# Cutting the first loads of a graph-attention kernel into six transfers, with block 0's passes first

### What is the reference?

```python
q = query @ Wq.T + bq
k = key @ Wk.T + bk
v = value @ Wv.T + bv
scores = jnp.einsum('nd,md->nm', q, k) / scale
adj_scores = scores * adj_matrix
adj_scores = jnp.where(jnp.abs(adj_scores) < 1e-05, -1000000000.0, adj_scores)
prob = jax.nn.softmax(adj_scores, axis=-1)
x = jnp.einsum('nm,md->nd', prob, v)
return x @ Wm.T + bm
# the result: _layernorm(x + that), N = 4096 rows of D = 512
```

### What was edited?

`FRONT` counts columns of float32 in each partition, so 640 is 320 KB. The first transfer now ends after x0 and one block of Wq0, the second brings the other three blocks, the third x1 and the left half of Wq1, the fourth the right half of Wq1; slices 2 and 3 still come in one transfer each. The warming matmuls behind the noise go from 9 to 7. TensorE takes all three passes of block 0 first, then those of block 1, and in slice 1 it finishes more of the left half before it asks for the right. ScalarE and VectorE make the parts in the order that fits.

```diff
-WARM_FLAT, WARM_UP = 2, 9
+WARM_FLAT, WARM_UP = 2, 7
-FRONT = (768, 768, 512, 1024, 1024)
+FRONT = (640, 384, 768, 256, 1024, 1024)
...
             high_high(0, 0)
+            pe.wait_ge(wq_lo_first, 1)
+            high_low(0, 0)
+            pe.wait_ge(xt_lo, 1)
+            low_high(0, 0)
             pe.wait_ge(wq_second, 1)
             high_high(0, 1)
+            low_high(0, 1)
             pe.wait_ge(wq_lo_left, 1)
-            high_low(0, 0)
             high_low(0, 1)
-            pe.wait_ge(xt_lo, 1)
-            low_high(0, 0)
-            low_high(0, 1)
             pe.wait_ge(wq_right, 1)
...
             high_high(1, 0)
             high_high(1, 1)
-            pe.wait_ge(next_right, 1)
-            high_high(1, 2)
-            high_high(1, 3)
             pe.wait_ge(xt_lo, 2)
-            for o in range(C):
-                low_high(1, o)
+            low_high(1, 0)
+            low_high(1, 1)
             pe.wait_ge(wq_lo_left, 2)
             high_low(1, 0)
             high_low(1, 1)
+            pe.wait_ge(next_right, 1)
+            for o in (2, 3):
+                high_high(1, o)
+                low_high(1, o)
...
-            round_x_left(1, 1)
-            act.wait_ge(front_in[2], 16)
+            round_x_left(1, 2)
...
             dve.tensor_copy(wq_h[:, 0, 0:P], wq_s[:, 0, 0:P]).then_inc(wq_first, 1)
+            dve.wait_ge(wq_first, 1)
+            minus_hi(wq_l[:, 0, 0:P], wq_s[:, 0, 0:P], wq_h[:, 0, 0:P]).then_inc(wq_lo_first, 1)
+            lower_x(0)
+            dve.wait_ge(front_in[1], 16)
             dve.tensor_copy(wq_h[:, 0, P:2 * P], wq_s[:, 0, P:2 * P]).then_inc(wq_second, 1)
-            dve.wait_ge(wq_first, 1)
             dve.wait_ge(wq_second, 1)
-            lower_wq_left(0)
-            lower_x(0)
-            round_x_right(1, 1)
+            minus_hi(wq_l[:, 0, P:2 * P], wq_s[:, 0, P:2 * P], wq_h[:, 0, P:2 * P]).then_inc(wq_lo_left, 1)
             dve.wait_ge(wq_right, 1)
             lower_wq_right(0)
+            round_x_right(1, 2)
             lower_x(1)
-            dve.wait_ge(front_in[2], 16)
-            dve.tensor_copy(wq_h[:, 1, HALVES[1]], wq_s[:, 1, HALVES[1]]).then_inc(next_right, 1)
             dve.wait_ge(next_left, 1)
             lower_wq_left(1)
+            dve.wait_ge(front_in[3], 16)
+            dve.tensor_copy(wq_h[:, 1, HALVES[1]], wq_s[:, 1, HALVES[1]]).then_inc(next_right, 1)
```

More of the change, by code:

```diff
@@ L156, in gnn_attention @@
         wq_first, wq_second, wq_right = sem("wq_first"), sem("wq_second"), sem("wq_right")
-        wq_lo_left, wq_lo_right = sem("wq_lo_left"), sem("wq_lo_right")
+        wq_lo_first, wq_lo_left, wq_lo_right = sem("wq_lo_first"), sem("wq_lo_left"), sem("wq_lo_right")
         next_left, next_right = sem("next_left"), sem("next_right")
@@ L466, in _ @@
             act.activation(wq_h[:, 0, HALVES[1]], wq_s[:, 0, HALVES[1]], ACT.Copy).then_inc(wq_right, 1)
-            round_x_left(1, 1)
-            act.wait_ge(front_in[2], 16)
+            round_x_left(1, 2)
             act.activation(wq_h[:, 1, HALVES[0]], wq_s[:, 1, HALVES[0]], ACT.Copy).then_inc(next_left, 1)
             for c in (2, 3):
-                act.wait_ge(front_in[c + 1], 16)
+                act.wait_ge(front_in[c + 2], 16)
                 act.activation(xt_h[:, c], xt_s[:, c], ACT.Copy).then_inc(xt_whole, 1)
@@ L641, in _ @@
             for c in (2, 3):
-                dve.wait_ge(front_in[c + 1], 16)
+                dve.wait_ge(front_in[c + 2], 16)
                 dve.tensor_copy(wq_h[:, c], wq_s[:, c]).then_inc(wq_whole, 1)
```

### What did one profiled run look like?

One profiled execution on the slowest core, in us unless ns is written; L12 is line 12 of the kernel. 1 busy time (PEld: TensorE's weight loads), 2 busy tenths in 40 slices (PEclk: granted clock), 3 DMA queues, 4 the chain that ended last, 5 costly groups with the idle time before them and its releaser, 6 DMA issues.

```text
span 229.0 us, 2557 instructions; the slowest of 8 cores (227.8 to 229.0 us)
## 1 busy us (share of the span) xinstructions
PE 222.6 (97%) x994; PEld 184.4 (80%) x994; DVE 193.5 (85%) x214; ACT 118.7 (52%) x135; POOL 20.4 (9%) x16
## 2 busy tenths in 40 slices
PE   8799999999999999999999999999999999999992
PEld 7588888888888888888888888888888888888881
DVE  3589989797099999998899999999999999843763
ACT  2359696553156765763324865655555566310422
POOL 0002300000000000000003006600000000005022
PEclk9999999999999999999999999999999999999999
DMA  7899974006999685773501943414150000000013
GB/s 175 269 327 342 325 248 163 0 3 173 279 312 323 215 284 175 258 218 152 183 0 25 277 138 112 139 44 122 66 183 0 0 3 0 0 0 0 3 46 137
DMA packets 10285, 32.74 MB, mean 143 GB/s; under 512 B 801, under 2 KB 929, under 8 KB 8226
## 3 DMA queue, kind: packets, MB, share of 16 engines
q1 hardware_dynamic: 10274, 32.58, 44.6%
HBM read 31.53 MB, written 1.05 MB: 142 GB/s over the span
## 4 chain that ended last, share of the span: by engine, by line
PE 93%; DMA 3%; DVE 1%; issue 1%; ACT 0%; POOL 0%; SPq 0%; POOLq 0%; ACTq 0%
PE bank L268 29%; PE bank L267 29%; PE bank L269 29%; DMA xw_s<-xw_in 3%; PE bank L284 1%; PE bank L292 1%; PE bank L288 1%; PE bank L402 0%; PE bank L399 0%; PE bank L406 0%; SPq L232 0%; DVE y L845 0%; DVE stats L853 0%; POOLq L90 0%; POOL rs L582 0%
## 5 line engine op out<-in xcount | busy, mean ns | idle before, releaser
L267 PE MATMUL bank<-qp_h,hi 128*128 128x512 f32 x128 | 49.8, 389 | 0.0
L268 PE MATMUL bank<-qp_l,hi 128*128 128x512 f32 x128 | 49.8, 389 | 0.0
L269 PE MATMUL bank<-qp_h,lo 128*128 128x512 f32 x128 | 49.8, 389 | 0.0
L267 PE MATMUL bank<-p_h,hi 128*128 128x512 f32 x124 | 48.2, 389 | 0.0
L268 PE MATMUL bank<-p_l,hi 128*128 128x512 f32 x124 | 48.2, 389 | 0.0
L269 PE MATMUL bank<-p_h,lo 128*128 128x512 f32 x124 | 48.2, 389 | 0.0
L595 DVE TENSOR_TENSOR lo<-raw,hi 128x1024 fp32r<-128x1024 f32 x34 | 41.9, 1240 | 0.1
L443 ACT ACTIVATE hi<-raw 128x1024 fp32r<-128x1024 f32 x34 | 35.4, 1046 | 6.1 <-DMA raw<-keyT_in 6.1
L508 ACT ACTIVATE mag<-t_s 128x1024 f32<-128x1024 f32 (+1 forms) x17 | 17.2, 1012 | 33.3 <-DVE t_s L700 33.3
L524 ACT ACTIVATE p_h<-t_s 128x1024 fp32r<-128x1024 f32 (+1 forms) x17 | 17.2, 1010 | 32.7 <-PE bank L269 32.6
L700 DVE TENSOR_TENSOR t_s<-bank,adj_s 128x1024 f32<-128x1024 f32 (+1 forms) x17 | 19.6, 1156 | 10.9 <-DMA adj_s<-adj_in 7.4
(11 more groups left out here) (101 smaller groups left out, 249.6 us busy)
## 6 DMA issues: line engine op xcount, KB each, us to landing
raw<-keyT_in SPq DMA_DIRECT2D x8, 1024.0 KB, 10.7
adj_s<-adj_in SPq DMA_DIRECT2D x8, 1024.0 KB, 8.8
raw<-value_in SPq DMA_DIRECT2D x8, 1024.0 KB, 6.4
xw_s<-xw_in SPq DMA_DIRECT2D x2, 512.0 KB, 8.9
wk_s<-Wk_in SPq DMA_DIRECT2D x4, 256.0 KB, 9.4
raw<-WmT_in SPq DMA_DIRECT2D x1, 1024.0 KB, 16.9
raw<-Wv_in SPq DMA_DIRECT2D x1, 1024.0 KB, 8.7
y<-x_in SPq DMA_DIRECT2D x1, 1024.0 KB, 7.0
```

The lines of the kernel that those rows point to most:

```text
L267: pe.matmul(dst, ah, bh, start=start, stop=False, skip_group_check=True)
L268: pe.matmul(dst, ah, bl, start=False, stop=False, skip_group_check=True)
L269: return pe.matmul(dst, al, bh, start=False, stop=stop, skip_group_check=True)
```

### How long did it take before?

| what | before |
|---|---|
| median of 3 runs | 230.52 us (230.38 to 231.13) |
| span of the profiled execution, slowest core (core 5) | 229.0 us |
| spans of all 8 cores | 227.8 to 229.0 us |
| TensorE busy in the span | 222.6 us, 97% |
| VectorE busy | 193.5 us, 85% |
| ScalarE busy | 118.7 us, 52% |
| DMA in the chain that ended last | 3% |

### What was expected?

TensorE, busy 97% of the span, gains only from waits in the first 15 us; slice 3 caps that at 0.7 us, and a little over half, 0.4 us, gives 230.1 us, 229.4 to 230.8 in 8 of 10 cases.

### Faster or slower?

The edit hardly moved the run time (+0.15%).

The changed kernel takes 230.89 us against 230.53 us before (medians of 22 runs each); the ratio is 1.0015, with a 95% interval of 1.0008 to 1.0022. It is a little slower, and the interval leaves out 1.

The account below looks back on a forecast made before the run.

Parts of the forecast that it names:

- an earlier start: In slice 0: Wq0 complete after 512 KB instead of 768 removes a 0.37 us wait; two warming matmuls less start TensorE slightly earlier.
- slice 1: TensorE's slice 1 on the slowest core: start near 8.35 us instead of 9.24, 0.9 us earlier, not kept whole.
- slices 2 and 3 come as before: Transfers of slices 2 and 3 unchanged: slice 2 could start at most 0.85 us earlier, slice 3 at 14.08 instead of 14.80.
- the cap: Limit on the slowest core's gain, set at slice 3 by the last low part: 0.7 us.
- a way to a loss: A sixth transfer may push slices 2 and 3 back 1.35 us, slice 3 to 15.4 us, giving 231.1 us; slower had 0.18.
- from one core to the slowest of eight: Time is the slowest core's; others may have less idle time to lose, so a little over half was kept: 0.4 us.

### Why was the prediction wrong?

The forecast was 230.1 us, a gain of 0.4 us; measured was 230.89 us against 230.53 before, a loss of 0.15%. That the change would stay within 0.3% had been given the largest chance, 0.57. It came out so, but on the other side of zero and not by the working of the forecast; that part is luck.

*Main cause.* The new cuts of the transfers cost the time, not TensorE's new order or the two warming matmuls less. With the five old transfers put back into the changed kernel, order and warming kept, the ratio to before is 1.0003 (0.9991 to 1.0016) instead of 1.0015 (1.0008 to 1.0022). These intervals overlap, but the mean core (the mean span of the eight cores over all runs) tells the two apart: 228.35 against 228.52 us, with standard errors of 0.03 and 0.02. Of the cuts, the runs point at one: x1, the x of slice 1, no longer comes in the second transfer. With x1 moved into one transfer with Wq1's left half in the kernel before, the old first transfer kept, the ratio is 1.0020 (1.0011 to 1.0029). One step of VectorE's order went with that move. With the same step and six transfers, but x1 left in the second, the ratio is 1.0011 (1.0002 to 1.0020), and the mean core 228.50 instead of 228.64 us (standard errors 0.05 and 0.04). So x1's place is the likely cause, shown apart neither from that step nor, in the changed kernel, from the smaller first transfer.

*How the cuts cost it is not shown.* From the first matmul of the scores to the end every traced core, 88 in eleven kernels, takes 200.5 to 200.9 us, so a late core became late before the scores. Over the runs the mean core lost 0.08 us there, and the slowest of eight 0.37 us (228.81 to 229.18 us), and the time is the slowest core's. In the trace of the changed kernel four of eight cores wait for the third transfer ahead of slice 1, 0.18 to 0.98 us; before, one core waited there. But slice 1 begins no later for that, at 8.00 to 8.93 us against 8.20 to 9.24 before, and with a sixth transfer alone three cores waited too, without a loss (ratio 1.0000). The core that ended last was held by the x of slice 2, which came late (see slices 2 and 3 below). One traced execution doesn't show which landing it is over the runs.

*Step that held: an earlier start.* Two warming matmuls less and a smaller first transfer were to let TensorE begin a little earlier, and Wq0 was to be complete sooner. The first matmul moved from 5.02 to 4.66 us in the mean of the cores, and the waits in slice 0, 0.17 to 0.80 us on five cores before, vanished.

*Term that was mis-sized: slice 1.* It was to begin at about 8.35 us, from 896 KB by 7.5 us and two copies in a row. This held in the mean: x1's copy began at 7.46 us and slice 1 at 8.47. But the gain was then read as 0.9 us, against the 9.24 us of the one core that was last in the trace before. In the mean of the cores slice 1 had begun at 8.66 us, so the term was worth 0.19 us.

*Step that failed: slices 2 and 3 come as before.* On the core that was last, slice 3 was to be free to begin 0.7 us earlier than its 14.80 us, as soon as VectorE's last low part was done. Slice 3 began at 14.92 us on the core that was last after the change, and at 14.15 us in the mean, against 14.16 before. The copy of x2, the x of slice 2, began at 10.31 us in the mean instead of 9.75, and at 11.28 on the last core. In no trace does slice 3 begin sooner than 3.64 us behind that copy, and four of eight cores stood within 0.1 us of that floor; nothing of the 0.19 us was left at slice 3. By this floor the cap was 0.57 us (10.59 + 3.64 is 14.23) even with x2 as early as before. Why x2 came later stays open; its copies scatter over 1.8 and 1.3 us among the cores of these two executions. The forecast had named a way to a loss, 231.1 us, by a sixth transfer that pushes slices 2 and 3 back by a whole step of 1.35 us. The measured time is nearer to that figure, but the sixth transfer alone, in the kernel before, left x2's copy at 9.78 us, moved x3's from 11.25 to 11.61, and gave a ratio of 1.0000.

*Step that failed: from one core to the slowest of eight.* The forecast kept a little over half of the late core's gain, 0.4 us, since a core whose data come at another moment "has less idle time to lose". That core was late because its data landed late in that execution, the copy of Wq1's left half beginning at 8.68 us against a mean of 7.91; in the execution traced after the change it was another core. So its waits weren't a store of time to be taken; they showed how far landings scatter. The slowest core lost 0.37 us where 0.4 us was to be gained. The range, 229.4 to 230.8 us, missed the time by 0.09 us, and gave the wider spread no room.

*What stays open.* x1 alone in the third transfer and all of Wq1 in the fourth cost as much (1.0018 in the kernel before, 1.0016 in the changed one), although x1 was then rounded before Wq1 came. TensorE waited for Wq1 there, whose copy began at 8.21 and 8.22 us in the mean, against 7.93 in a kernel with x1 in the second transfer and six transfers as well. But another such kernel showed 8.22 and wasn't slower, and these are single executions. Nor is it the same picture: there the mean core rose to 228.79 and 228.69 us, and the slowest stood 0.36 and 0.47 us above it, against 0.37 before and 0.66 in the change. Whether one cause stands behind both wasn't settled.

### What carries over to other kernels?

Where the time is that of the slowest of several cores, read a wait on all of them before pricing it: a wait on the core that was last in one trace can be a late landing of that execution; here another core was last in the next trace. An earlier start is worth only what the next landing leaves of it, and the limits stand in a row: here slice 1's copies, and right behind them x2's landing with a chain of 3.64 us. Test a regrouping of transfers by the mean core and the slowest core over many runs, and first alone in the old kernel. The traces of single executions could not tell apart kernels whose mean core differs by 0.35 us over the runs (228.44 and 228.79): their scores began at 28.00 and 27.95 us.

### What did the hardware show that was not expected?

In the changed kernel with x1 put back into the second transfer (transfers of 640 and 896 columns ahead), core 2 had to wait for block 1 of slice 0. Its TensorE timeline, lines of L284 alone:

```profile
7.43 0.53 PE L284 MATMUL bank<-xt_h,wq_h 128*128 128x512 f32 x1 [1.30 <-DVE wq_h L632]
...
8.61 0.63 PE L284 MATMUL bank<-xt_h,wq_h 128*128 128x512 f32 x1
...
9.46 0.63 PE L284 MATMUL bank<-xt_h,wq_h 128*128 128x512 f32 x1
```

The same core by stretches (length; busy us and instructions of TensorE, its weight loads, VectorE, ScalarE and GpSimd; granted TensorE clock; DMA share, GB/s):

```profile
6.00:7.40 1.40, 0.13 (x1) 0.00 (x0) 0.23 (x1) 0.25 (x1) 0.00 (x0) 1.00 0.80 251
7.40:9.00 1.60, 1.57 (x4) 1.28 (x5) 1.49 (x5) 0.78 (x3) 0.00 (x0) 0.61 0.97 294
9.00:11.00 2.00, 2.00 (x6) 1.58 (x5) 1.75 (x6) 0.65 (x2) 0.00 (x0) 0.50 0.93 244
...
12.50:14.00 1.50, 1.50 (x8) 1.20 (x8) 1.38 (x6) 0.68 (x2) 0.00 (x0) 1.00 1.07 341
```

TensorE was all but idle from 6.0 to 7.4 us. The granted clock then fell to 0.50, the 1.2 GHz level, matmuls followed each other every 0.43 us instead of 0.23, and slice 1 began at 11.17 us where the other seven cores began it between 8.32 and 9.62. It ended at 230.9 us, the others between 228.1 and 229.3. So a wait of 1.3 us cost this core more than its own length. It doesn't always: with x1 and all of Wq1 in one third transfer, a core waited 1.54 us ahead of slice 1 and ended at 229.0 us with a mean granted clock of 1.000, while the latest cores of that kernel's other runs, at 231.0 to 231.6 us, had 0.987 to 0.989. The Trainium skill ("TensorE: Matmul & The Clock Gate", section "What's actually happening") states that the lower clock is the default and that activity lifts it; the 0.50 after the idle stretch, and 1.00 again from 12.5 us, agree with that.

The other thing is how far the transfers of one queue overlap. They differ in the size of their packets, so the trace's records of single packets show them apart: on the core that ended last in the changed kernel's trace the first packet of the fourth transfer (1,024 bytes) starts at 4.61 us, and the last of the third (3,072 bytes) ends at 7.32 us. x1's copy, which waits for the third, began at 7.65 us there, 0.33 us after that last packet; over the eight cores these copies begin between 6.50 and 8.07 us. The Trainium skill ("DMA: Bandwidth & Descriptors", section "Why a DMA increments its semaphore by 16 and not by 1") states that a transfer's engines finish independently and only the full count means that all has landed; the overlap agrees with the first of these, and no run here tests the second.
